# Keys of three quads and masks of three streams in one transfer each, and half the descriptor space

## The chip, the cores and the metric

The kernel runs on one NeuronCore of one Trainium2 chip. The metric is the device time of one execution in microseconds (us). Before the change it is 1109.8 us, the median of three runs (1108.53 to 1110.08).

## The reference

A graph layer on 3,125 nodes of 128 features and 100,000 edges, sorted by destination node; each edge has one of 5 types. For every type and each of 8 heads, a query made from the destination node meets a key made from the source node, a softmax runs over the edges of that type that enter a node, and the source's value is summed with these weights:

```python
for r in range(R):
    mask = edge_types == r
    q = jnp.einsum('eh,khd->ekd', x_dst, W_Q[r])
    k = jnp.einsum('eh,khd->ekd', x_src, W_K[r])
    v = jnp.einsum('eh,khd->ekd', x_src, W_V[r])
    logits = (q * k).sum(-1) / scale + attn_bias[r][None, :]
    masked_logits = jnp.where(mask[:, None], logits, NEG)
    max_v = jax.ops.segment_max(masked_logits, dst, num_segments=n)
    exp_l = jnp.where(mask[:, None], jnp.exp(masked_logits - max_v[dst]), 0.0)
    sum_exp = jax.ops.segment_sum(exp_l, dst, num_segments=n)
    attn = exp_l / (sum_exp[dst] + 1e-12)
    out = out + jax.ops.segment_sum(attn[:, :, None] * v, dst, num_segments=n)
out = out @ out_proj_w.T + out_proj_b      # then LayerNorm(x + out), and LayerNorm(x + that)
```

## The kernel before

The edges are cut into 196 quads of 512 edges. A setup phase (to about 66 us) makes a table of keys and values in HBM, one row per node and type (`KVtab`), a small table of the destination of each edge relative to its quad (`Ktab`, 512 values of bf16 for a quad) and a table of segment masks (`Mtab`, 1,282 values of bf16 for a quad). Then the quads run in 66 turns. A turn takes one quad from each of three streams, quads i, 66 + i and 132 + i of the edge list; the steps of the loops count quads, three to a turn, and `turn_of` and `quad_of` translate. In the last two turns only two streams have a quad of their own.

One quad passes through five engines:

- POOL (`gpsimd_fast`, L1687) issues four indirect gathers, 128 rows of 1 KB of `KVtab` each, into a ring that holds 15 quads (`KR`). Before it begins quad m it waits until the queries of quad m - 3 are expanded (`q_expanded`), and, from quad 15 on, until the quad that stood in that place of the ring has been weighed.
- SP (`sync_fast`) loads, all on one queue and in program order: the keys of a quad (`load_keys`, L750: one row of `Ktab` copied to 128 partitions, ring of three, waits until ScalarE has read the quad three before), the query window (`load_q`, L762, waits until TensorE is done with the quad three before), and the masks of a turn (`load_masks`, L778: for each stream one row of `Mtab` copied to 40 partitions, so 120 partitions in three transfers; a ring of three turns, `MR`; from turn 3 on it waits for VectorE's last scan of the turn three before).
- ScalarE (`keys`, L881 and L885) turns the keys into a one-hot matrix, TensorE (L1794) expands the queries with it, VectorE (L1298, L1312) multiplies with the gathered keys and sums to logits.
- Once a turn, VectorE runs four scans over the 120 rows of stream, type and head (L1375, L1390, L1404, L1288): running maximum, and sums, forward and back, with the masks. ScalarE copies the masks to PSUM for some of them (`put_masks`, L923).
- Ten steps later the values are weighed (VectorE, L665) and collected by TensorE (L1850), and the nodes are added up, projected and normalized.

At the start of the main part SP issues, in this order: the keys of quads 0 to 2, the masks of turns 0 to 2, two blocks of features for later queries (`load_x`), and the first two blocks of query rows from SBUF to HBM (`put_early`, L784, `Qfast<-ring`). Only when the first of these stores has landed may `load_q(0)` read it back as the first query window (it waits for `qf_stored`), and only then can TensorE expand the queries of quad 0. Nothing reorders this: the order is written out by hand, and waits on semaphores tie the engines together.

The program reserves descriptor space in SBUF for the gathers that POOL issues, 16 KB of each partition when nothing is said.

Of the kernel before, what the change touches and what calls it, by code (L numbers as in the profile page):

```python
# [7 lines left out]
R = 5  # L8
H = 8
# [3 lines left out]
NQ = 196  # L13
# [19 lines left out]
MR = 3  # L33
# [9 lines left out]
G = 3  # L43
STREAM = 66
NW = STREAM
# [3 lines left out]
MROW = 641  # L49

F32 = mybir.dt.float32
BF16 = mybir.dt.bfloat16
# [3 lines left out]
ACT = mybir.ActivationFunctionType  # L56
# [3 lines left out]
def low_block(q):  # L60
    return max(16 * q - 30, 0) // 128
# [6 lines left out]
def turn_of(m):  # L68

    if m < 192:  # L70
        return m // G, m % G
    if m < NQ:
        return 64 + (m - 192) // 2, (m - 192) % 2
    return STREAM, m - NQ


def quad_of(m):
    i, g = turn_of(m)
    return STREAM * g + i


def home(m):
# [252 lines left out]
def build(nc, x_t, x_b, w_kv, w_q, w_o, params, edges, natural, firsts, out):  # L335
    ctx = ExitStack()
    with ctx:
        def sb(name, shape, dt=F32):
            return ctx.enter_context(nc.sbuf_tensor(name, shape, dt))
# [4 lines left out]
        def sem(name):  # L344
            return ctx.enter_context(nc.semaphore(name))

        def sems(name, n):
            return [sem(f"{name}{k}") for k in range(n)]
# [6 lines left out]
        RK = nc.dram_tensor("Ktab", [NQP, 512], BF16).ap()  # L355
        MT = nc.dram_tensor("Mtab", [NQP, 2 * MROW], BF16).ap()
# [113 lines left out]
        ab = room.take([4 * C], BF16)  # L470
# [12 lines left out]
        mk = sb("mk", [GH, MR, MROW, 2], BF16)  # L483
        carry = sb("carry", [GH, 64])
        av = sb("av", [128, AR, 4 * C])
        rkb = sb("rkb", [128, 3, 512], BF16)
        qwin = sb("qwin", [128, 3, C])
        xqT = sb("xqT", [128, 2, C])
        ohn = sb("ohn", [128, AR, 4, 32])
# [3 lines left out]
        npid = sb("npid", [128, 1])  # L493
# [28 lines left out]

        x_ready = sem("x_ready")
        kv_in = sems("kv_in", 6)
        rk_in, keys_dist, onehot = sems("rk_in", 3), sem("keys_dist"), sem("onehot")
        qwin_in, tq_stored, xq_in = sems("qwin_in", 3), sems("tq_stored", 2), sems("xq_in", 2)
        qsum, qcut = sem("qsum"), sem("qcut")
        q_expanded, q_times_k, logit = sem("q_expanded"), sem("q_times_k"), sem("logit")
# [1 line left out]
        mask_in, spread_out, kept, turned = sems("mask_in", MR), sem("spread_out"), sem("kept"), sem("turned")  # L530
# [210 lines left out]
        def sync_fast(e):  # L741
            kq = [e.alloc_register(f"kq{m}") for m in range(8)]

            def load_keys(m):
                if m == 0:
                    e.wait_ge(rk_stored, 2 * 16)
                if m >= 3:
                    e.wait_ge(keys_dist, m - 2)
                q = quad_of(m)
                e.dma_start(rkb[:, m % 3, :], RK[q:q + 1, :].partition_broadcast(128)).then_inc(rk_in[m % 3], 16)  # L750

            def load_q(m):
                q = quad_of(m)
                for b in range(low_block(q), last_block(q) + 1):
                    if b in FIRST_Q:
                        e.wait_ge(qf_stored[FIRST_Q.index(b)], 16)
                    else:
                        n = LATER_Q.index(b)
                        e.wait_ge(tq_stored[n % 2], 16 * (n // 2 + 1))
                if m >= 3:  # L760
                    e.wait_ge(q_expanded, m - 2)
                e.dma_start(qwin[:, m % 3, :],  # L762
                            QF[bass.ds(window(e, kq, kbm, m, R, NQ), 128), :]).then_inc(qwin_in[m % 3], 16)

            def load_x(n):
                if n >= 2:
                    e.wait_ge(qsum, 2 * (n - 2) + 2)
                b = LATER_Q[n]
                e.dma_start(xqT[:, n % 2, :], x_t[:, b * 128:(b + 1) * 128]).then_inc(xq_in[n % 2], 16)

            def load_masks(i):
                if i == 0:
                    e.wait_ge(mt_stored, 2 * 16)
                if i >= MR:
                    e.wait_ge(full_sum, TOTAL[i - MR])
                for g in range(G):
                    q = STREAM * g + i
                    e.dma_start(mk[g * R * H:(g + 1) * R * H, i % MR, :, :].rearrange("p e k -> p (e k)"),  # L778
                                MT[q:q + 1, :].partition_broadcast(R * H)).then_inc(mask_in[i % MR], 16)

            def put_early(n):
                e.wait_ge(vset, VSET[f"eb {n}"])
                q = FIRST_Q[n]
                e.dma_start(QF[q * 640:(q + 1) * 640, :].rearrange("(p r) c -> p (r c)", r=R),  # L784
                            eqb[:, n, :, :].rearrange("p r c -> p (r c)")).then_inc(qf_stored[n], 16)

            for m in range(3):
                load_keys(m)
            for i in range(MR):
                load_masks(i)  # L790
            load_x(0)
            load_x(1)
            put_early(0)
            put_early(1)
            load_q(0)
            put_early(2)
            load_q(1)
            put_early(3)
            load_q(2)
            for s in range(plan.steps):  # L800
                n = s // QSTEPS
                if s + 3 < NQ:
                    load_keys(s + 3)
                for m in query_loads(s):
                    load_q(m)
                if s % QSTEPS == 0 and 1 <= n and n + 1 < len(LATER_Q):
                    load_x(n + 1)
                if s in X_IN:
                    k = X_IN[s]
                    e.dma_start(xs[:, 5 * k:5 * k + 5, :].rearrange("p b c -> p (b c)"),  # L810
                                x_b[:, 5 * k * C:(5 * k + 5) * C]).then_inc(xb_in[k], 16)
                if s in plan.total and plan.total[s] + MR <= NW:
                    load_masks(plan.total[s] + MR)
                for o in plan.norm2.get(s, []):
                    b = plan.order[o]
                    e.wait_ge(n2_done, o + 1)
                    n = min(128, N - b * 128)
                    e.dma_start(out[b * 128:b * 128 + n, :], hb[0:n, o % 10, :]).then_inc(out_put[o % 10], 16)
            for o in range(NB - 10, NB):
                e.wait_ge(out_put[o % 10], 16 * (o // 10 + 1))  # L820
            for n in (len(LATER_Q) - 2, len(LATER_Q) - 1):
                e.wait_ge(tq_stored[n % 2], 16 * (n // 2 + 1))
            for k in range(len(X_IN)):
                e.wait_ge(xb_in[k], 16)
# [46 lines left out]

        def scalar_fast(e):
            def keys(m):
                e.wait_ge(rk_in[m % 3], 16 * (m // 3 + 1))
                if m >= 1:
                    e.wait_ge(onehot, m)
                else:
                    e.wait_ge(q_lift, len(FIRST_Q))
                    e.wait_ge(q4_lift, len(FIRST_Q))
                    table_stored(e)  # L880
                e.activation(ab[:, :], rkb[:, m % 3, :], ACT.Abs, bias=npid[:, 0:1]).then_inc(keys_dist, 1)  # L881
                e.wait_ge(keys_dist, m + 1)
                if m >= OR:
                    e.wait_ge(q_expanded, m - OR + 1)
                e.activation(ohr[:, m % OR, :], ab[:, :], ACT.Relu, bias=one[:, 0:1], scale=-1.0).then_inc(onehot, 1)  # L885
# [28 lines left out]

            def put_masks(i):

                e.wait_ge(mask_in[i % MR], 48 * (i // MR + 1))
                e.wait_ge(full_sum, TOTAL[i - 1])
                for lo, hi in ((0, 512), (512, 640)):
                    if lo:  # L920

                        e.wait_ge(spread_out, i + 1)
                    e.activation(LT[0:GH, 512 + lo:512 + hi],  # L923
                                 mk[:, i % MR, 1 + lo:1 + hi, :].rearrange("p e k -> p (e k)").bitcast(F32),
                                 ACT.Copy).then_inc(masks_put, 1)
# [310 lines left out]
        def vector_fast(e):  # L1236
# [127 lines left out]
            def forward(i):  # L1364

                e.wait_ge(turned, i + 1 if i < LASTW else i + 2)
                e.wait_ge(mask_in[i % MR], 48 * (i // MR + 1))
                if i == LASTW:
                    e.wait_ge(mask_in[(i + 1) % MR], 48 * ((i + 1) // MR + 1))
                if i >= 3:  # L1370
                    e.wait_ge(full_max, BACKWARD[i - 3])
                for k, (a, b) in enumerate(forward_runs(i)):
                    if i or k:
                        e.wait_ge(run_max, (FORWARD[i - 1] if i else 0) + k)
                    e.tensor_tensor_scan(  # L1375
                        at_ring(Fb, i, a, b, 0), mask_at(i, 0, a, b, 0), turned_at(i, a, b),
                        at_ring(Fb, i, a - 1, a, 0) if i or k else LOW, ALU.add, ALU.max).then_inc(run_max, 1)
# [633 lines left out]
```

## Time and profile before

| what | value |
|---|---|
| median of 3 runs | 1109.8 us |
| the profiled execution's own time | 1113.78 us |
| its span, first to last instruction | 1111.0 us |
| busy: PE, DVE, ACT, POOL | 86%, 88%, 47%, 69% |
| HWDGE queue of SP (q1) | 79602 packets, 85.54 MB, 25.6% of 16 engines |
| queue of the gathers (q0) | 37632 packets, 102.81 MB, 32.5% of 16 engines |

The busy shares are averages over the whole span. PE is TensorE, DVE is VectorE, ACT is ScalarE; SPq and POOLq are the parts of SP and POOL that issue transfers. POOL's 69% does not count the stretch between two gathers in which its sequencer prepares the next one; the page calls that idle time "issue". The profiled execution took 3.98 us more than the median of the runs; the sums below are made against its rows and then set off from the median.

### The profile page before, as it was taken

How to read it: one execution, taken by the hardware profiler on the slowest of the kernel's cores; microseconds unless marked ns; L12 is line 12 of the kernel's file. 1: busy time of each engine (PE TensorE's matmuls, PEld its weight loads, DVE VectorE, ACT ScalarE, POOL GpSimd, SP SyncE). 2: the span in 40 equal slices, each digit the busy share in tenths (PEclk: the TensorE clock that was granted, in tenths of full speed). 3: DMA queues.
4: the chain of work that ended last, by engine and by line, in shares of the span. 5: the costliest groups of instructions: out<-in, count | busy, mean ns of one | idle time of the engine just before them, and what ended most of it. 6: DMA issues, size and time to landing. Idle time of an engine off the chain costs nothing.

```text
span 1111.0 us, 17147 instructions
## 1 busy us (share of the span) xinstructions
PE 950.6 (86%) x4312; PEld 862.8 (78%) x4312; DVE 980.5 (88%) x1834; ACT 519.6 (47%) x960; POOL 762.3 (69%) x859
## 2 busy tenths in 40 slices
PE   9946589888998998997898988988899969998786
PEld 4525578878987988897797987877788869998786
DVE  2725789899998999899999999999999899999996
ACT  4644444454454454444454444554544444444422
POOL 1046777777777777777777777777777777777750
PEclk9986656566556556555557565566755555555555
DMA  8886566665666656565766665666565656555500
GB/s 322 350 280 203 178 198 196 181 175 160 175 186 184 180 168 176 171 180 165 190 186 178 179 175 165 199 184 175 164 170 168 170 156 176 166 167 164 166 14 13
DMA packets 121368, 198.62 MB, mean 179 GB/s; under 512 B 22845, under 2 KB 79546, under 8 KB 121166
## 3 DMA queue, kind: packets, MB, share of 16 engines
q0 software_dynamic: 37632, 102.81, 32.5%
q1 hardware_dynamic: 79602, 85.54, 25.6%
q10 hardware_dynamic: 4032, 9.13, 2.2%
q8 instruction: 37, 0.61, 0.2%
q14 instruction: 65, 0.53, 0.2%
HBM read 170.49 MB, written 26.89 MB: 178 GB/s over the span
## 4 chain that ended last, share of the span: by engine, by line
DVE 42%; issue 23%; PE 18%; DMA 10%; POOL 4%; DVEq 2%; SPq 1%; ACT 0%; ACTq 0%; POOLq 0%
DMA ring<-KVtab,kvi 8%; DVE LT L1312 6%; DVE pool L1375 6%; PE pp L1850 6%; DVE pool L1404 5%; DVE av L665 4%; DVE pool L1276 4%; PE pp L1794 4%; POOL ring L1687 4%; PE pp L567 3%; DVE pool L1298 3%; DVE Tt L1288 3%; PE pp L1833 2%; DVE Yt L1361 2%; DVE ohn L645 2%
## 5 line engine op out<-in xcount | busy, mean ns | idle before, releaser
L1687 POOL DMA_INDIRECT ring<-KVtab,kvi x784 | 744.8, 950 | 306.0 <-issue 228.1
L1794 PE MATMUL pp<-qwin,pool 128*128 128x128 f32 x1568 | 366.6, 409 | 37.1 <-DVE pool L1298 19.8
L1794 PEld LDWEIGHTS pp<-qwin,pool 128*128 128x128 f32 x1568 | 328.5, 307 | 56.2 <-issue 43.4
L1850 PEld LDWEIGHTS pp<-ohn,av 128*128 128x128 f32 x1464 | 305.2, 313 | 10.6 <-DVE av L665 10.6
L1850 PE MATMUL pp<-ohn,av 128*128 128x32 f32 x1464 | 299.5, 373 | 8.7 <-DVE av L665 8.4
L1833 PEld LDWEIGHTS pp<-sel,pool 120*128 120x128 f32 (+1 forms) x536 | 128.6, 324 | 72.7 <-issue 71.3
L1298 DVE TENSOR_TENSOR pool<-pp,ring 128x512 f32<-128x512 f32 x196 | 133.1, 679 | 55.6 <-DMA ring<-KVtab,kvi 30.6
L1833 PE MATMUL pp<-sel,pool 120*128 120x24 f32 (+1 forms) x536 | 133.0, 396 | 53.8 <-DVE av L665 52.5
L881 ACT ACTIVATE pool<-rkb,npid 128x512 bf16<-128x512 bf16 x196 | 139.7, 713 | 53.7 <-DMA rkb<-Ktab 51.4
L908 ACT ACTIVATE Et<-pool 120x512 f32<-120x512 f32 (+1 forms) x66 | 41.6, 631 | 247.2 <-DVE pool L1276 247.2
L885 ACT ACTIVATE pool<-pool,one 128x512 f32<-128x512 bf16 x196 | 141.5, 722 | 6.4
L1312 DVE TENSOR_REDUCE LT<-pool 128x32 f32<-128x512 f32 x196 | 134.2, 685 | 0.7 <-issue 0.5
L665 DVE TENSOR_TENSOR av<-ring,pp 128x512 f32<-128x512 f32 x183 | 123.7, 676 | 0.0
L1810 PE MATMUL LT<-ident,LM 128*120 128x128 f32 (+1 forms) x268 | 65.9, 395 | 48.2 <-DVE Yt L1361 44.9
L935 ACT ACTIVATE LT<-Tt,tiny 120x512 f32<-120x512 f32 (+1 forms) x63 | 43.5, 690 | 124.8 <-DVE Tt L1288 124.7
L1810 PEld LDWEIGHTS LT<-ident,LM 128*120 128x120 f32 (+1 forms) x268 | 46.3, 201 | 66.1 <-issue 60.0
L1390 DVE TENSOR_TENSOR_SCAN Mt<-LT,pool 120x576 f32<-120x576 bf16 (+1 forms) x63 | 83.5, 1325 | 2.2
L1375 DVE TENSOR_TENSOR_SCAN pool<-mk,pool,LT 120x512 f32<-120x512 bf16 x66 | 82.9, 1256 | 0.0
L1288 DVE TENSOR_TENSOR_SCAN Tt<-LT,pool 120x576 f32<-120x576 bf16 (+1 forms) x63 | 82.7, 1313 | 0.0
L1404 DVE TENSOR_TENSOR_SCAN pool<-LT,pool,Et 120x512 f32<-120x512 bf16 x63 | 80.3, 1274 | 0.2
L943 ACT ACTIVATE pool<-Yt 120x512 f32<-120x512 f32 (+2 forms) x82 | 43.2, 545 | 62.0 <-DVE Yt L1361 62.0
L923 ACT ACTIVATE LT<-mk 120x512 f32<-120x512 f32 x126 | 54.3, 431 | 18.8 <-DVE LM L1322 18.7
(128 smaller groups left out, 738.8 us busy)
## 6 DMA issues: line engine op xcount, KB each, us to landing
rkb<-Ktab SPq DMA_DIRECT2D x196, 128.0 KB
mk<-Mtab SPq DMA_DIRECT2D x201, 100.2 KB
KVtab<-pool SPq DMA_DIRECT2D x25, 640.0 KB, 5.6
ring<-KVtab,kvi POOLq DMA_INDIRECT x784, 2.8
qwin<-Qfast SPq DMA_DIRECT2D x196, 64.0 KB
Qfast<-pool ACTq DMA_DIRECT2D x21, 320.0 KB, 3.6
xs<-in_x_b SPq DMA_DIRECT2D x5, 320.0 KB, 4.4
out<-hb SPq DMA_DIRECT2D x24, 64.0 KB, 2.4
```

Of the source, the lines that this page charges most:

```text
L665: return e.tensor_tensor(weighed_at(f).rearrange("p j (h d) -> p j h d", d=D), kv[:, home(m), :, C:2 * C].rearrange("p j (h d) -> p j h d" ...
L881: e.activation(ab[:, :], rkb[:, m % 3, :], ACT.Abs, bias=npid[:, 0:1]).then_inc(keys_dist, 1)
L885: e.activation(ohr[:, m % OR, :], ab[:, :], ACT.Relu, bias=one[:, 0:1], scale=-1.0).then_inc(onehot, 1)
L1288: e.tensor_tensor_scan(Tt[:, a - base:b - base][:, ::-1], total_mask(i, a, b)[:, ::-1], at_ring(Sb, i, a, b, 64)[:, ::-1], 0.0 if k == 0 e ...
L1298: e.tensor_tensor(prod[:, :].rearrange("p (j c) -> p j c", j=4), pp[2 + m % 2][:, :].rearrange("p (j c) -> p j c", j=4), kv[:, home(m), :, ...
L1312: e.tensor_reduce(LW[:, i % 3, :, g, :], prod[:, :].rearrange("p (j h d) -> p j h d", j=4, d=D), AX.X, ALU.add).then_inc(logit, 1)
L1375: e.tensor_tensor_scan(at_ring(Fb, i, a, b, 0), mask_at(i, 0, a, b, 0), turned_at(i, a, b), at_ring(Fb, i, a - 1, a, 0) if i or k else LOW ...
L1404: e.tensor_tensor_scan(at_ring(Sb, i, a, b, 64), sum_mask(i, a, b), Et[:, a - base:b - base], at_ring(Sb, i, a - 1, a, 64) if i or k else ...
L1687: e.indirect_dma_start(kv[:, home(m), j, :], None, KV, bass.IndirectOffsetOnAxis(kvi[:, 4 * q + j:4 * q + j + 1], 0)).then_inc(kv_in[m % 6 ...
L1794: last = e.matmul(pp[2 + m % 2][:, j * C:(j + 1) * C], ohr[:, m % OR, j * C:(j + 1) * C], qwin[:, m % 3, :], start=True, stop=True)
L1833: last = e.matmul(to[0:m, :, j, :], Wb[:, p:p + 4 * m].rearrange("p (n j) -> p n j", j=4)[:, :, j], sel.rearrange("p g h -> p (g h)"), sta ...
L1850: last = e.matmul(sums_at(f)[:, 0:n], weighed_at(f)[:, j, :], hot_at(f)[:, j, 0:n], start=(j == 0), stop=(j == 3))
```

## The change

Three edits and what goes with them.

Keys: `load_keys` takes a turn in place of a quad and brings the rows of all its quads in one transfer of 128 partitions x 3 rows x 512 values. The buffer `rkb` becomes two turns of three rows where it was three rows. Turn i is loaded after ScalarE has read the last quad of turn i - 2, at the step of that quad (`KEYS_IN`); so 66 transfers of keys in place of 196.

Masks: `load_masks` brings the 120 partitions of a turn in one transfer in place of three. The destination has 120 partitions; the source is written as 3 rows, each repeated 40 times. 67 transfers in place of 201. Those who wait for masks wait for 16 counts in place of 48.

Descriptor space: 8 KB of each partition in place of 16 KB. The ring of gathered quads keeps its fifteen places, `KR` is not touched.

```diff
+def quads_of(i):
+    return [m for m in range(NQ) if turn_of(m)[0] == i]
+
+KEYS_IN = {quads_of(i - 2)[-1]: i for i in range(2, NW)}
...
-        rkb = sb("rkb", [128, 3, 512], BF16)
+        rkb = sb("rkb", [128, 2, G, 512], BF16)
...
-            def load_keys(m):
-                if m == 0:
+            def load_keys(i):
+                if i == 0:
                     e.wait_ge(rk_stored, 2 * 16)
-                if m >= 3:
-                    e.wait_ge(keys_dist, m - 2)
-                q = quad_of(m)
-                e.dma_start(rkb[:, m % 3, :], RK[q:q + 1, :].partition_broadcast(128)).then_inc(rk_in[m % 3], 16)
+                n = len(quads_of(i))
+                if i >= 2:
+                    e.wait_ge(keys_dist, quads_of(i - 2)[-1] + 1)
+                e.dma_start(rkb[:, i % 2, 0:n, :],
+                            RK[i:i + (n - 1) * STREAM + 1:STREAM, :].partition_broadcast(128)).then_inc(rk_in[i % 2], 16)
...
-                for g in range(G):
-                    q = STREAM * g + i
-                    e.dma_start(mk[g * R * H:(g + 1) * R * H, i % MR, :, :].rearrange("p e k -> p (e k)"),
-                                MT[q:q + 1, :].partition_broadcast(R * H)).then_inc(mask_in[i % MR], 16)
+                e.dma_start(mk[:, i % MR, :, :].rearrange("p e k -> p (e k)"),
+                            MT[i:i + 2 * STREAM + 1:STREAM, None, :].broadcast_to([G, R * H, 2 * MROW])).then_inc(
+                                mask_in[i % MR], 16)
...
-            for m in range(3):
-                load_keys(m)
+            for i in range(2):
+                load_keys(i)
...
-                if s + 3 < NQ:
-                    load_keys(s + 3)
+                if s in KEYS_IN:
+                    load_keys(KEYS_IN[s])
...
-                e.wait_ge(rk_in[m % 3], 16 * (m // 3 + 1))
+                i, g = turn_of(m)
+                e.wait_ge(rk_in[i % 2], 16 * (i // 2 + 1))
...
-                e.activation(ab[:, :], rkb[:, m % 3, :], ACT.Abs, bias=npid[:, 0:1]).then_inc(keys_dist, 1)
+                e.activation(ab[:, :], rkb[:, i % 2, g, :], ACT.Abs, bias=npid[:, 0:1]).then_inc(keys_dist, 1)
...
-                e.wait_ge(mask_in[i % MR], 48 * (i // MR + 1))
+                e.wait_ge(mask_in[i % MR], 16 * (i // MR + 1))
...
-    nc = bacc.Bacc("TRN2", target_bir_lowering=False, num_devices=1)
+    nc = bacc.Bacc("TRN2", target_bir_lowering=False, num_devices=1, dynamic_dma_scratch_size=8192)
```

The order on SP's queue changes. At the start of the main part it stood like this (before; `rkb` are the keys, `mk` the masks, `Qfast<-ring` the stores of the first query rows, `qwin` the query windows):

```order
L750 DMA rkb<-Ktab 128x512 [waits rk_stored]
L750 DMA rkb<-Ktab 128x512 x2
L778 DMA mk<-Mtab 40x1282 [waits mt_stored]
L778 DMA mk<-Mtab 40x1282 x8
L769 DMA xqT<-in_x_t 128x128 x2
L784 DMA Qfast<-ring 128x640 [waits vset] x2
L581 TENSOR_LOAD kbm [waits qf_stored0]
L582 ISA
L762 DMA qwin<-Qfast 128x128
L784 DMA Qfast<-ring 128x640 [waits vset]
```

With the change the same place is:

```order
L757 DMA rkb<-Ktab 128x3x512 [waits rk_stored]
L757 DMA rkb<-Ktab 128x3x512
L784 DMA mk<-Mtab 120x1x1282 [waits mt_stored]
L784 DMA mk<-Mtab 120x1x1282 x2
L777 DMA xqT<-in_x_t 128x128 x2
L791 DMA Qfast<-ring 128x640 [waits vset] x2
L588 TENSOR_LOAD kbm [waits qf_stored0]
L589 ISA
L770 DMA qwin<-Qfast 128x128
```

Three loads of keys become two of three times the size, nine loads of masks become three of three times the size, and all of them stay ahead of the first store of query rows, on which the first query window waits.

In the loop, around the first load of masks for a later turn (turn 3), SP's queue before was:

```order
L810 DMA xs<-in_x_b 128x640
L750 DMA rkb<-Ktab 128x512 [waits keys_dist]
L581 TENSOR_LOAD kbm [waits q_expanded,qf_stored3,qf_stored2]
L582 ISA
L762 DMA qwin<-Qfast 128x128
L778 DMA mk<-Mtab 40x1282 [waits full_sum]
L778 DMA mk<-Mtab 40x1282 x2
L750 DMA rkb<-Ktab 128x512 [waits keys_dist]
L582 ISA [waits q_expanded,qf_stored0]
L762 DMA qwin<-Qfast 128x128
L750 DMA rkb<-Ktab 128x512 [waits keys_dist]
L582 ISA [waits q_expanded,tq_stored0,qf_stored1]
```

And with the change:

```order
L817 DMA xs<-in_x_b 128x640
L757 DMA rkb<-Ktab 128x3x512 [waits keys_dist]
L588 TENSOR_LOAD kbm [waits q_expanded,qf_stored3,qf_stored2]
L589 ISA
L770 DMA qwin<-Qfast 128x128
L784 DMA mk<-Mtab 120x1x1282 [waits full_sum]
L589 ISA [waits q_expanded,qf_stored0]
L770 DMA qwin<-Qfast 128x128
L589 ISA [waits q_expanded,tq_stored0,qf_stored1]
L770 DMA qwin<-Qfast 128x128
```

The three loads of masks are one; the loads of keys that stood between the query windows are gone, and one load for a whole turn stands two query windows ahead of the masks' place. No instruction moves on the other four engines.

## Rows read from the trace of the kernel before

**Rows 1.** The waits of the whole run: engine, line, waited for: us, times, longest.

```profile
POOL ring L1687 <- issue: 228.1, 748, 0.3
...
ACT pool L881 <- DMA rkb<-Ktab: 51.4, 46, 15.1
...
DVE pool L1298 <- DMA ring<-KVtab,kvi: 30.6, 25, 5.3
...
PE pp L1794 <- DMA qwin<-Qfast: 15.8, 2, 15.6
...
POOL ring L1687 <- PE pp L1794: 7.8, 16, 3.2
```

**Rows 2.** The gathers, line L1687: ns min/median/max, first and last start.

```profile
L1687 POOL DMA_INDIRECT ring<-KVtab,kvi x784: 942/949/1495, 68.0 to 1053.5; - x196
...
DMA to landing us min/median/max: 2.6/2.8/6.3
```

**Rows 3.** Timeline of POOL at the start of the gathers.

```profile
81.96 0.95 POOL L1687 DMA_INDIRECT ring<-KVtab,kvi  x1 [0.30 <-issue]
86.12 0.95 POOL L1687 DMA_INDIRECT ring<-KVtab,kvi  x1 [3.21 <-PE pp L1794]
87.37 0.94 POOL L1687 DMA_INDIRECT ring<-KVtab,kvi  x1 [0.30 <-issue]
```

**Rows 4.** The chain that ended last, 71 to 87 us: start, us, what.

```profile
71.98 8.85 DMA Qfast<-ring
...
81.77 1.90 DMA qwin<-Qfast
...
83.80 2.06 PE pp L1794 x8
...
86.12 0.95 POOL ring L1687
```

**Rows 5.** Timeline of SP at the start of the main part.

```profile
65.87 1.31 SPq L750 DMA_DIRECT2D rkb<-Ktab  x3
67.22 3.61 SPq L778 DMA_DIRECT2D mk<-Mtab  x9
70.88 1.06 SPq L769 DMA_DIRECT2D xqT<-in_x_t  x2
71.98 1.57 SPq L784 DMA_DIRECT2D Qfast<-ring  x2
81.77 0.36 SPq L762 DMA_DIRECT2D qwin<-Qfast  x1
```

**Rows 6.** Stretches: us, busy (x) of each engine, clock, share of transfers.

```profile
72.00:78.00 6.00, 0.00 (x0) 0.00 (x0) 0.00 (x0) 1.85 (x4) 4.68 (x5) 0.62 0.92 279
```

**Rows 7.** Transfers in 1058 to 1064 us, where only the last three mask loads run.

```profile
DMA packets 150, 0.31 MB, mean 51 GB/s; under 512 B 30, under 2 KB 30, under 8 KB 150
...
q1 hardware_dynamic: 150, 0.31, 17.1%
...
mk<-Mtab SPq DMA_DIRECT2D x3, 100.2 KB
```

**Rows 8.** One load of keys: how many, and its size.

```profile
rkb<-Ktab SPq DMA_DIRECT2D x196, 128.0 KB
```

**Rows 9.** Timeline of SP, TensorE and VectorE around one load of masks.

```profile
549.26 1.91 PE L1794 MATMUL pp<-qwin,pool 128*128 128x128 f32 x8
...
550.19 1.05 SPq L778 DMA_DIRECT2D mk<-Mtab  x3
...
552.64 0.37 SPq L762 DMA_DIRECT2D qwin<-Qfast  x1
...
561.32 1.91 PE L1794 MATMUL pp<-qwin,pool 128*128 128x128 f32 x8
```

**Rows 10.** Timeline of the end: the last masks, and the scans that read them.

```profile
1059.75 1.04 SPq L778 DMA_DIRECT2D mk<-Mtab  x3
...
1072.73 1.66 DVE L1375 TENSOR_TENSOR_SCAN pool<-mk,pool,LT 120x512 f32<-120x512 bf16 x2
```

More of the change, by code:

```diff
@@ L524, in build @@
         kv_in = sems("kv_in", 6)
-        rk_in, keys_dist, onehot = sems("rk_in", 3), sem("keys_dist"), sem("onehot")
+        rk_in, keys_dist, onehot = sems("rk_in", 2), sem("keys_dist"), sem("onehot")
         qwin_in, tq_stored, xq_in = sems("qwin_in", 3), sems("tq_stored", 2), sems("xq_in", 2)
@@ L1366, in forward @@
                 e.wait_ge(turned, i + 1 if i < LASTW else i + 2)
-                e.wait_ge(mask_in[i % MR], 48 * (i // MR + 1))
+                e.wait_ge(mask_in[i % MR], 16 * (i // MR + 1))
                 if i == LASTW:
-                    e.wait_ge(mask_in[(i + 1) % MR], 48 * ((i + 1) // MR + 1))
+                    e.wait_ge(mask_in[(i + 1) % MR], 16 * ((i + 1) // MR + 1))
                 if i >= 3:
```

## The prediction

> **What bounds the kernel now.** I read the waits of the whole run first [rows 1]. POOL stands out: of its idle time between gathers nearly all, 228.1 us in 748 pieces of at most 0.3 us, is "issue", which nobody causes; TensorE made it wait in 16 places, 7.8 us in all, of which one is 3.2 us. So POOL issues gathers back to back. Their line gives the pace [rows 2]: 784 gathers, the first at 68.0 and the last at 1053.5 us. The one real gap is at the start [rows 3]: after twelve gathers (three quads) POOL stood still until 86.12 us, 3.21 us in place of the usual 0.30. Without these 2.9 us the pace is (1053.5 - 68.0 - 2.9) / 783 = 1.255 us a gather, and 5.02 us a quad, without a break for 966 us. VectorE, at 88%, follows closely, and it waited for gathers 30.6 us in all [rows 1]; that is its slack against POOL. The time is therefore: when POOL may go on after its twelfth gather, plus 772 gathers, plus an end of about 57 us behind the last one. What happens to keys and masks counts only where it moves one of these three.
>
> What sets the first of them is shown by the chain [rows 4], and the reader should follow it back: POOL at 86.12 waits for TensorE's first expansion (83.80, 2.06 us), this for the first query window (81.77, 1.90), and this for the first store of query rows, which SP issued at 71.98 and which took 8.85 us to land. Ahead of that store on the same queue stand the keys and the masks [rows 5]: three loads of keys from 65.87 and nine of masks from 67.22. In 72 to 78 us the transfer engines were busy 0.92 of the time [rows 6]: the store was queued behind the masks.
>
> **The masks: how many engines carry one load.** In 1058 to 1064 us only the three mask loads of the last turn run, 3 x 40 = 120 rows, but 150 packets, 30 of them small [rows 7]. The 30 are the completion marks, one from each engine that took part: 10 engines a load, four rows each. 10 is the largest number up to 16 that divides 40. The changed load has 120 partitions on one side and, as the diff writes it, 3 rows outermost on the other. If a share must be a whole part of both sides, the largest number is 3: three engines with 40 rows each, thirteen with none. If only the partitions count it is 15 engines with 8 rows. No row of before has two different counts, so the trace leaves this open; I take 3. The Trainium skill, "DMA: Bandwidth & Descriptors", section "Why a DMA increments its semaphore by 16 and not by 1", says that the slowest dimension of each access pattern is looked at and the largest number up to 16 is taken that divides both, and that these are always the lowest-numbered engines on SP's queue. By that rule it is 3, and always the same three; rows 7 agree with it for 40 and 40. The same page's rules for authors advise to join many small transfers, which by itself would speak for the change.
>
> **What a row costs.** In rows 7 the queue kept engines busy for 17.1% of 16 x 6.00 us = 16.4 us, so 0.137 us for each of the 120 rows of 2.5 KB, or 53 us for a MB.
>
> **The start, before and after.** Before, nine mask loads put 9 x 4 = 36 rows on each of ten engines; after, three loads put 3 x 40 = 120 rows on each of three. The store behind them needs all of its engines, so it lands with the slowest: 84 rows more, 84 x 0.137 = 11.5 us. The keys ahead of it: one load is 128 KB, 8 KB an engine [rows 8]; before three, after the same as six. 24 KB more at 53 us a MB is 1.3 us. The issue of six loads less on SP (9 took 3.61 us [rows 5]) saves nothing, since the queue and not SP holds the store; one load of keys less is issued ahead of the first masks, 1.31 / 3 = 0.4 us. Sum: 11.5 + 1.3 - 0.4 = 12.4 us. From below: before, part of the wait was the gathers' share of the engines, and POOL stops gathering at about 83 us, so the last rows run alone, and a row alone can take less than 0.137 since that includes the marks and the overlap of issue; at 0.10 the 84 rows are 8.4 us, and I put the lower end at 8. From above: while gathers run, 36 rows went by between about 67.5 and 77 us if the store's 8.85 us are read that way, 0.20 to 0.23 us a row; until 83 us that leaves some 55 of 120 rows for later, and the sum becomes 15, at 0.20 throughout 17. I take 12, by the price of the row, and keep 8 to 17. While this goes on POOL stands still, and it has no reserve with which to catch up: all of it goes through to the end.
>
> **The rest of the run.** Keys: ScalarE waited 51.4 us for them, 46 times, the longest 15.1 at the start [rows 1]. These waits go, since keys now come a turn ahead, but ScalarE is 47% busy, TensorE waits for its turn anyway, and POOL does not get faster: 0, at best -1 at the end of the run, at worst 0. Masks: one load now takes 40 x 0.137 = 5.5 us on three engines, up to 40 x 0.20 = 8 us with gathers between, against 12 rows before. What is queued behind it is the next query window. Masks are issued at 550.19, a window at 552.64, and TensorE uses that window at 561.32 [rows 9]: 11.1 us from the masks to the use, against 5.5 to 8 plus the 1.90 us of a window [rows 4]. It fits, by 1 to 4 us; and VectorE and POOL stand behind it with their own reserve. The masks themselves are loaded three turns, some 43 us, before their use. A gather's rows wait on three engines for a mask row now and then, 0.14 us each, some tenths on a landing of 2.8 us [rows 2]; VectorE's 30.6 us of slack covers 64 turns of 0.3 us = 19 us. POOL's pace: 0, bounds -0 and +8. The end: the last masks are issued at 1059.75 and read at 1072.73 [rows 10]: 13 us of room for 5.5 + 2.
>
> **The descriptor space.** Gathers land 2.8 us after issue and come every 1.25 us, so two or three are under way. In 784 gathers the durations lie at 942/949/1495 ns [rows 2]: whatever happens when the space has been gone round once leaves no step. Half of it: 0. From above, if POOL had to stand for one landing once a turn, 66 x 2.8 = 185 us; from below nothing, for a smaller space gives no time back. I take 0, since no row shows a wait for space. The Trainium skill (same page, "Terms") has 16 bytes for a descriptor, and its section on the descriptor swizzle 9 for each engine in a transfer to 128 partitions; by these, 8 KB would hold an estimated 8192 / 16 / 9 = 56 gathers.
>
> **Sum.** Profiled: 1113.78 + 12 = 1125.8 us; off the median, 1109.8 + 12 = 1121.8, and I say 1122 us.
>
> **The rivals.**
>
> Wide masks: the load runs over 15 engines, or over changing ones. Then each engine carries 3 x 8 = 24 rows at the start in place of 36, -12 x 0.137 = -1.6 us, keys +1.3, the issue up to -2: 1107.5 to 1110, the change not slower. It decides at the first store of query rows: if that lands within 9 us, this is it. For it: on the SBUF side 120 divides well. Against it: nothing in the diff divides the other side by more than 3. 18%: 8 faster, 10 within 0.2%.
>
> Masks crowd the loop: on three engines a gather or a window is late once a turn, and VectorE uses up its slack and delays TensorE and then POOL. It begins where a turn loses over 30.6 / 64 = 0.5 us; 0.2 us beyond that is 12 us, together with the start 1134; if windows came 1 us late at each turn, 64 us more, 1186. For it: the fit of 1 us in the worst case above. Against it: reserve behind each of them. 12%, most of it below 1136.
>
> The space binds: a row of POOL would show gaps on POOL's own account. Each 0.01 us a gather is 8 us, and one landing once a turn the 185 us above. 4%, 1130 and up; against it stand 784 even durations.
>
> One engine carries a whole load: 360 rows at the start, 324 x 0.137 = 44 us, 1154. 3%.
>
> **How the numbers follow.** Forecast 63%, its own range 1118 to 1127 by 8 and 17 us. With the rivals: faster by over 0.2% 8%, within 0.2% 10%, slower 82%; 0.2%, or 2.2 us, is about what a measurement of this kernel can tell. For the range, the upper half of the wide masks' case and the lower half of the crowded loop: 1109 to 1134.
>
> **What would show it.** In the changed profile the last mask load alone has, by itself, 123 packets, 3 of them marks, and its queue's total falls from 79602 by 130 x 16 marks of keys and 2010 - 201 of masks, 3,889. The first store of query rows lands some 20 us after issue, not 8.85; POOL's stop after the twelfth gather is 13 to 16 us long, not 3.21; the first scan of the loop and all else keep their distance to it; the pace of POOL stays at 1.25 us, and so does the end. ScalarE's waits for keys are gone. Wrong would be: a store that lands in 9 us (wide masks), a POOL that waits in the middle for TensorE, or gathers that are more than 1.26 us apart.

## The result and the profile after the change

The changed kernel takes 1122.74 us, the median of 6 runs (1120.59 to 1124.19); the kernel before, run beside it, 1109.43 us (6 runs, 1107.60 to 1110.08). The ratio is 1.0122, 95% interval 1.0108 to 1.0136: 1.2% slower. The forecast was 1122 us.

Read first what every count of transfers says. These lines of the page of the changed kernel are its span, the queue of the gathers, SP's queue, and two entries of its list of transfers (how many, KB of one):

```profile
span 1121.8 us, 16883 instructions
...
q0 software_dynamic: 37632, 102.81, 38.2%
q1 hardware_dynamic: 75713, 85.52, 25.4%
...
rkb<-Ktab SPq DMA_DIRECT2D x64, 384.0 KB
mk<-Mtab SPq DMA_DIRECT2D x67, 300.5 KB
```

SP's queue has 79602 - 75713 = 3,889 packets less, which is, to the packet, 130 loads of keys less at 16 completion marks each, and 201 marks of masks (67 x 3) where there were 2010 (201 x 10). (The list leaves out the keys of the last two turns, which have two quads.) So a load of masks leaves on three engines. The last one shows it alone, 10 us in which nothing else moves: 120 rows and 3 marks, where before there were 150 packets with 30 marks [rows 7]. The queue kept engines busy for 9.5% of 16 x 10 us = 15.2 us, 0.127 us a row.

```profile
DMA packets 123, 0.31 MB, mean 31 GB/s; under 512 B 3, under 2 KB 3, under 8 KB 123
## 3 DMA queue, kind: packets, MB, share of 16 engines
q1 hardware_dynamic: 123, 0.31, 9.5%
```

The gathers' queue moved the same bytes but was busy for 38.2% and not 32.5% of the engines' time: 0.325 x 16 x 1111.0 / 37632 = 0.154 us a packet before and 0.382 x 16 x 1121.8 / 37632 = 0.182 after. Between 200 and 1000 us the median packet of a gather takes 0.16 us as before, but the slowest hundredth over 1.5 us and not over 0.65. So a few of them wait long, probably in the three crowded engines; which engine a packet was on was not read. The kernels below with masks on ten engines all have 0.153 to 0.158 us a packet, the one with nothing but the masks joined 0.167. What that costs is read from the waits of the whole run (engine, line, waited for: us, times, longest):

```profile
POOL ring L1695 <- issue: 228.7, 750, 0.3
...
DVE pool L1306 <- DMA ring<-KVtab,kvi: 40.0, 16, 6.5
PE pp L1802 <- DMA qwin<-Qfast: 28.7, 2, 25.5
POOL ring L1695 <- PE pp L1802: 15.3, 9, 12.5
...
ACT pool L889 <- DMA rkb<-Ktab: 5.9, 2, 5.1
```

Against [rows 1]: POOL's own account is the same (228.7 in 750 pieces; 228.1 in 748). Its waits for TensorE went from 7.8 to 15.3 us, and one of them is 12.5. VectorE's for gathers went from 30.6 to 40.0. ScalarE's for keys fell from 51.4 to 5.9. The long wait is the stop after the twelfth gather. POOL's timeline there (start, us, what, idle before it):

```profile
80.09 0.95 POOL L1695 DMA_INDIRECT ring<-KVtab,kvi  x1 [0.30 <-issue]
93.56 0.95 POOL L1695 DMA_INDIRECT ring<-KVtab,kvi  x1 [12.53 <-PE pp L1802]
94.82 0.94 POOL L1695 DMA_INDIRECT ring<-KVtab,kvi  x1 [0.30 <-issue]
```

Before, it was 3.21 us [rows 3]. The chain of waits behind it, and SP's timeline of the same place:

```profile
68.52 5.69 SPq L777
...
74.26 0.96 SPq L777
...
75.27 12.98 DMA Qfast<-ring
...
89.22 1.88 DMA qwin<-Qfast
...
91.24 2.06 PE pp L1802 x8
...
93.56 0.95 POOL ring L1695
```

```profile
63.67 0.92 SPq L757 DMA_DIRECT2D rkb<-Ktab  x2
64.64 3.84 SPq L784 DMA_DIRECT2D mk<-Mtab  x3
68.52 6.70 SPq L777 DMA_DIRECT2D xqT<-in_x_t  x2
75.27 1.60 SPq L791 DMA_DIRECT2D Qfast<-ring  x2
```

The reader should compare this with [rows 4, 5]. The store of query rows lands 12.98 us after it was issued, not 8.85. That is only part of the delay: the two loads of features ahead of it, which took SP 1.06 us to issue before, took 6.70. SP itself stood behind its three loads of masks, and so issued the store late. From the first issue of features to the landing it is 68.52 to 88.25, 19.7 us, against 70.88 to 80.83, 10.0 us before. Counted from the first load of keys it is 24.6 against 15.0, 9.6 us more. The packets of the masks themselves, told by their size, ran from 68.8 to 77.2 us before and from 67.4 to 86.6 us now.

The share of transfers in three stretches shows how the burst thins out to few engines (us; busy of PE, PEld, DVE, ACT, POOL; clock, share, GB/s):

```profile
72.00:78.00 6.00, 0.00 (x0) 0.00 (x0) 0.00 (x0) 2.39 (x5) 4.48 (x6) 0.50 0.83 174
78.00:84.00 6.00, 0.00 (x0) 0.00 (x0) 0.00 (x0) 0.00 (x0) 2.43 (x3) 0.50 0.64 230
84.00:90.00 6.00, 0.00 (x0) 0.00 (x0) 0.00 (x0) 0.00 (x0) 0.00 (x0) 0.50 0.11 42
```

In the third, POOL has stopped and 0.11 of 16 engines is 1.8 engines on the average: the last rows of masks. After 93 us the kernel runs as before. The gathers of the changed kernel:

```profile
L1695 POOL DMA_INDIRECT ring<-KVtab,kvi x784: 942/949/1471, 66.1 to 1063.0; - x196
```

The account of the two spans: the stop, +9.3; from the first gather to the last without the stop 984.3 us against 982.3, +2.0 (some gathers took longer than 0.95 us to issue); from the last gather to the end 58.8 against 57.4, +1.4; and the first gather came 1.9 us earlier, probably chance: it lies anywhere between 65.5 and 68.0 us in the profiles of this study. Sum +10.8, the difference of the spans. The medians differ by 13.3: the profiled execution of before took 4.4 us more than its median (1109.43), that of the changed kernel 1.5 us more. Without the 1.9 us of setup the account gives 12.7.

### The profile page after: what moved, and what is told of

It is laid out like the page before. It is cut to its first block, busy times and chain, and to the rows that moved or that the text cites. A ratio compares the mean times of both kernels' runs of the same rounds, so it can differ in the third digit from the quotient of the medians.

```text
span 1121.8 us, 16883 instructions
## 1 busy us (share of the span) xinstructions
PE 954.1 (85%) x4312; PEld 868.7 (77%) x4312; DVE 979.4 (87%) x1834; ACT 518.5 (46%) x960; POOL 763.9 (68%) x859
## 3 DMA queue, kind: packets, MB, share of 16 engines
q0 software_dynamic: 37632, 102.81, 38.2%
q1 hardware_dynamic: 75713, 85.52, 25.4%
## 4 chain that ended last, share of the span: by engine, by line
DVE 45%; issue 24%; DMA 13%; PE 11%; DVEq 3%; POOL 3%; SPq 1%; ACT 0%; POOLq 0%; ACTq 0%
DMA ring<-KVtab,kvi 11%; DVE LT L1320 7%; DVE pool L1383 6%; DVE av L672 5%; DVE pool L1412 5%; DVE pool L1306 4%; DVE pool L1284 3%; PE pp L574 3%; PE pp L1858 3%; DVE Yt L1369 3%; DVE Tt L1296 3%; POOL ring L1695 3%; DVE ohn L652 2%; DVE Mt L1398 2%; DVE aggT L1261 2%
## 5 line engine op out<-in xcount | busy, mean ns | idle before, releaser
L1695 POOL DMA_INDIRECT ring<-KVtab,kvi x784 | 746.5, 952 | 313.8 <-issue 228.7
L1858 PEld LDWEIGHTS pp<-ohn,av 128*128 128x128 f32 x1464 | 309.1, 317 | 9.7 <-DVE av L672 9.6
L1858 PE MATMUL pp<-ohn,av 128*128 128x32 f32 x1464 | 303.4, 377 | 7.1 <-DVE av L672 7.0
```

Source lines behind the costliest of these rows:

```text
L1695: e.indirect_dma_start(kv[:, home(m), j, :], None, KV, bass.IndirectOffsetOnAxis(kvi[:, 4 * q + j:4 * q + j + 1], 0)).then_inc(kv_in[m % 6 ...
L1858: last = e.matmul(sums_at(f)[:, 0:n], weighed_at(f)[:, j, :], hot_at(f)[:, j, 0:n], start=(j == 0), stop=(j == 3))
```

## Experiments

Every kernel was run in turn with the kernel before on one chip: 1 to 4 on one (there the kernel before took 1111.49 us), 5 to 8 on a second (1109.51), 9 and 10 on a third (1108.90). So the ratios are to be compared, and not the times. The columns of the table are read from each trace: span, first gather, POOL's stop after the twelfth, first to last gather less that stop, last gather to the end.

| kernel | ratio [95%] | span | first | stop | run | end |
|---|---|---|---|---|---|---|
| before | 1 | 1111.0 | 68.0 | 3.2 | 982.3 | 57.4 |
| changed | 1.0122 [1.0108, 1.0136] | 1121.8 | 66.1 | 12.5 | 984.3 | 58.8 |
| 1 masks only | 1.0367 [1.0340, 1.0394] | 1150.7 | 67.2 | 10.8 | 1008.2 | 64.4 |
| 2 keys only | 1.0035 [1.0024, 1.0045] | 1111.4 | 65.8 | 3.5 | 980.9 | 61.2 |
| 3 space only | 0.9993 [0.9982, 1.0005] | 1105.6 | 65.5 | 1.1 | 981.6 | 57.3 |
| 4 four engines | 1.0072 [1.0053, 1.0092] | 1118.1 | 66.1 | 8.9 | 983.6 | 59.6 |
| 5 changed, first masks late | 1.0055 [1.0040, 1.0070] | 1115.5 | 65.8 | 0.3 | 990.6 | 58.8 |
| 6 before, first masks late | 0.9976 [0.9966, 0.9986] | 1106.9 | 66.7 | 0.3 | 981.8 | 58.1 |
| 8 keys only, weights after | 1.0011 [1.0000, 1.0023] | 1108.5 | 66.6 | 3.5 | 981.5 | 56.9 |
| 9 as 8, first masks late | 0.9988 [0.9977, 0.9998] | 1107.0 | 67.5 | 0.3 | 981.4 | 57.7 |
| 10 as 6, weights after | 0.9990 [0.9979, 1.0000] | 1106.5 | 66.8 | 0.3 | 981.1 | 58.3 |

My theory was the prediction's: three engines carry a load of masks, and the only price is paid at the start. Rivals: the loop pays too, the keys or the space do, or the number of transfers and not that of engines counts.

### 1. Masks in one transfer, nothing else

```diff
 # the kernel before, with load_masks of the changed kernel, and waits for 16 counts in place of 48
-                for g in range(G):
-                    q = STREAM * g + i
-                    e.dma_start(mk[g * R * H:(g + 1) * R * H, i % MR, :, :]..., MT[q:q + 1, :].partition_broadcast(R * H))
+                e.dma_start(mk[:, i % MR, :, :]..., MT[i:i + 2 * STREAM + 1:STREAM, None, :].broadcast_to([G, R * H, 2 * MROW]))
```

> The kernel before with the masks of a turn in one transfer; keys per quad and 16 KB of descriptor space as before. My theory (one load on three engines holds the first store of query rows): 1121 to 1123 us, with POOL's stop after the twelfth gather at 11 to 13 us, as in the changed kernel. Rival (the keys of two turns ahead of the masks, or the halved space, make up a good part): the stop stays under 10 us and the time under 1119.

Measured: 1153.03 us, ratio 1.0367 [1.0340, 1.0394]. The stop came nearly as expected (10.8 us), and with it 30 us that nothing in my theory had. The waits of this kernel, and its line of the chain that ended last, say where:

```profile
ACT pool L880 <- DMA rkb<-Ktab: 343.9, 69, 22.9
...
DVE pool L1403 <- ACT Et L907: 49.8, 44, 2.9
POOL ring L1686 <- PE pp L1793: 46.5, 36, 10.8
```

```profile
DMA rkb<-Ktab 37%; DVE Tt L1287 7%; PE pp L567 3%; SPq L776 3%; ACT pool L880 3%; POOL ring L1686 3%; ACT Et L907 2%; DVE pool L1297 2%; DVE LT L1311 2%; PE pp L1849 2%; DVE pool L1374 2%; DVE av L665 2%; DMA Qfast<-ring 1%; DVE pool L1403 1%; DVE pool L1275 1%
```

ScalarE waits 344 us for keys, against 51 [rows 1], and POOL stands longer than usual before 32 gathers beside the stop, 27 us in all. Loads of keys are 37% of the chain that ended last; in the kernel before and in the changed one they are not among its first fifteen entries. SP's timeline of a turn:

```profile
502.40 0.73 SPq L776 DMA_DIRECT2D mk<-Mtab  x1
503.18 0.46 SPq L750 DMA_DIRECT2D rkb<-Ktab  x1
503.92 0.34 SPq L762 DMA_DIRECT2D qwin<-Qfast  x1
```

The keys of a quad are issued right behind the masks, as in the kernel before, need all sixteen engines, and so end behind 40 rows on each of three: the six loads of keys in 500 to 535 us landed in 9.5 us at the median. ScalarE runs its work in program order, so while it waits for keys the exponentials of the softmax (`Et`) wait too, and VectorE's scan (L1403) waits for them: 49.8 us in 44 places, where it waited 0.4 us once in the kernel before (first line) and in the changed one (second). VectorE, at 88% the busiest engine of the kernel before, has little time to give. SP in its turn loads the next masks only when VectorE's last scan (`Tt`, L1287) is done, and the next keys stand behind these masks; that closes a ring, and the chain above goes round in it. So in the loop, too, three engines cost time: 26 us of the run, 7 of the end.

```profile
DVE pool L1404 <- ACT Et L908: 0.4, 1, 0.4
DVE pool L1412 <- ACT Et L916: 0.4, 1, 0.4
```

The changed kernel does not pay them: its keys are issued ahead of the masks and four to six quads before their use, not three. Which of the two counts was not separated. The two edits are not a sum: the joined masks cost 41 us where the keys come quad by quad, and beside keys by the turn 9 to 12 (13.3 less the 3.9 or the 1.2 us that the keys' edit costs in experiments 2 and 8).

### 2. Keys of a turn in one transfer, masks in three

```diff
 # the changed kernel, with load_masks of the kernel before, and waits for 48 counts in place of 16
-                e.dma_start(mk[:, i % MR, :, :]..., MT[i:i + 2 * STREAM + 1:STREAM, None, :].broadcast_to([G, R * H, 2 * MROW]))
+                for g in range(G):
+                    q = STREAM * g + i
+                    e.dma_start(mk[g * R * H:(g + 1) * R * H, i % MR, :, :]..., MT[q:q + 1, :].partition_broadcast(R * H))
```

> The changed kernel with the masks of a turn in three transfers again; keys of a turn in one, space 8 KB. My theory: 1108 to 1111 us, POOL's stop 3 to 5 us, ScalarE's waits for keys under 10 us and nothing gained by that. Rival (fewer waits for keys help the loop): below 1107. Rival (keys ahead or space cost): 1113 or more.

Measured: 1115.54 us, ratio 1.0035 [1.0024, 1.0045]; the ratio on 1109.4 us is 1113.3, above the 1108 to 1111 that I expected. The stop is 3.5 us, the run 980.9; ScalarE waits for keys 5.0 us once. The start is that of the kernel before, so it is the masks that stop POOL in the changed kernel. But the end is 61.2 us long, 3.8 more than before. The timeline there:

```profile
1051.15 3.08 POOL L672 TENSOR_TENSOR ring<-ring,av 128x512 f32<-128x512 f32 x3
...
1052.16 4.21 DVE L1285 SCALAR_TENSOR_TENSOR pool<-Mt,clamp,carry 120x64 f32<-120x64 f32 x1
1054.19 2.08 POOL L1707 TENSOR_TENSOR pool<-xs,beb 128x128 f32<-128x128 f32 x5
```

One short instruction of VectorE takes 4.21 us, while POOL, its gathers done, multiplies and adds without a gap. In the changed kernel the same instruction takes 0.27 us beside POOL's multiplications:

```profile
1064.58 3.09 POOL L672 TENSOR_TENSOR ring<-ring,av 128x512 f32<-128x512 f32 x3 [0.66 <-ACT av L992]
...
1066.47 0.27 DVE L1284 SCALAR_TENSOR_TENSOR pool<-Mt,clamp,carry 120x64 f32<-120x64 f32 x1
```

### 3. The descriptor space alone

```diff
 # the kernel before
-    nc = bacc.Bacc("TRN2", target_bir_lowering=False, num_devices=1)
+    nc = bacc.Bacc("TRN2", target_bir_lowering=False, num_devices=1, dynamic_dma_scratch_size=8192)
```

> The kernel before with 8 KB of descriptor space and nothing else. My theory: no change, 1109 within 2 us, pace of the gathers 1.255 us. Rival (the 2 us that the changed kernel's loop lost come from the space): 1111 to 1112, pace 1.257 or more.

Measured: 1110.65 us, ratio 0.9993 [0.9982, 1.0005]. No cost of the space can be told from nothing. The shorter stop of this one profile (1.1 us) also tells how much the stop varies: 1.1 to 3.5 us in the profiles with masks on ten engines ahead of the first store.

### 4. Four engines, number of transfers kept

```diff
 # the kernel before
-                                MT[q:q + 1, :].partition_broadcast(R * H)).then_inc(mask_in[i % MR], 16)
+                                MT[q:q + 1, None, :].broadcast_to([4, 10, 2 * MROW])).then_inc(mask_in[i % MR], 16)
```

The same bytes, packets and transfers; only the source is written as 4 times 10 repeats.

> The kernel before, still three mask transfers a turn with the same rows and bytes, but the source of each written as 4 times 10 repeats of its row, in place of 40. If the number of engines is the largest that divides the outermost counts of both sides, it is 4, ten rows each, 90 rows at the start in place of 36: the last turn's loads alone have 132 packets, and the time is 1109.4 plus about 54/84 of the 12.5 us of the stop that three engines make, 1115 to 1118. Rival (the number of transfers or the form of the instruction costs, not the engines): 1108 to 1111.

Measured: 1120.32 us, ratio 1.0072 [1.0053, 1.0092], which is 1117.4 on 1109.4 us and so within 1115 to 1118. The last three loads alone, in 1067 to 1080 us:

```profile
DMA packets 132, 0.31 MB, mean 24 GB/s; under 512 B 12, under 2 KB 12, under 8 KB 132
```

12 marks for three loads: four engines each. So the way in which the source is written decides: 40 and 40 give 10, 40 and 4 give 4, 120 and 3 give 3. No join is needed for a loss; it comes from the engines. (Joined masks on ten engines were not run.) It also prices a row a second time: nine loads put 90 rows on an engine in place of 36, and the stop grew from 3.21 to 8.86, 0.105 us a row. But the stop also depends on when the first gather comes; from the first load of keys to the landing of the store it is 21.9 us here (62.62 to 84.57), 7.0 more than before, 0.129 a row. In the changed kernel that way grew by 9.6 us; less 0.9 for keys by the prediction's own reckoning, that is 8.7 for 84 rows, 0.104. The end grew by 2.2 us and ScalarE's waits for keys to 228 us: the loop's cost is under way here.

### 5. The changed kernel, its first masks behind the third query window

```diff
 # the changed kernel
             for i in range(2):
                 load_keys(i)
-            for i in range(MR):
-                load_masks(i)
             load_x(0)
...
             load_q(2)
+            for i in range(MR):
+                load_masks(i)
             for s in range(plan.steps):
```

> The changed kernel with the three mask loads of the start moved behind the third query window; the masks of a turn still come over three engines. My theory: the start cost is only those loads ahead of the first store. POOL's stop is gone (under 0.5 us), the store lands within 6 us of its issue, and about 12 us fall off the changed kernel's 1.2% over before: ratio 1.000 to 1.004. Rival (the first scan, which needs the masks, now holds the rest; or the three engines cost in the loop): ratio 1.006 or more.

Measured: 1116.06 us, ratio 1.0055 [1.0040, 1.0070], between the 1.000 to 1.004 that I expected and the rival's 1.006. The stop is gone (0.3 us), and with it half of the loss, but the run is 6.3 us longer. POOL and SP show why:

```profile
103.82 0.94 POOL L1695 DMA_INDIRECT ring<-KVtab,kvi  x1 [8.16 <-PE pp L1802]
```

```profile
76.63 3.26 SPq L784 DMA_DIRECT2D mk<-Mtab  x3
80.18 6.91 SPq L770 DMA_DIRECT2D qwin<-Qfast  x2
87.15 0.42 SPq L757 DMA_DIRECT2D rkb<-Ktab  x1
87.85 6.57 SPq L770 DMA_DIRECT2D qwin<-Qfast  x1
```

The 120 rows of three engines now stand ahead of the fourth window and those after it, SP waits in their issue for 7 us as it did in that of the features, and POOL stops a few quads later for 8.2 us. Here, too, the cost follows the burst on the queue.

### 6. The kernel before, its first masks in that place

The nine loads of masks stand behind the third query window, as in experiment 5.

> The kernel before with the nine mask loads of the start moved behind the third query window. My theory: before's own stop of 1 to 3 us goes and nothing else changes: ratio 0.997 to 0.999. Rival (POOL is not the pace; another engine takes over): 1.000.

Measured: 1106.93 us, ratio 0.9976 [0.9966, 0.9986]. With ten engines the same move costs nothing further on: the stop is 0.3 us and the run 981.8. This kernel is faster than both.

### 7. Keys only, a second profile

The same kernel as in experiment 2, profiled once more.

> A second profile of the kernel with keys of a turn in one load and masks in three (e2_keys_only), which took 0.35% longer than before with an end of 61.2 us behind the last gather in place of 57.4, where one instruction of VectorE took 4.21 us in place of 0.27 while POOL weighed. If this is caused by the earlier keys and POOL's earlier weighing, the end is 61 us again with the same long instruction; if it was a chance of one execution, the end is about 57.5.

Measured: 1113.56 us in one run. The end is 61.3 us, and VectorE's instruction of line 1285 again takes over 4 us (4.23) beside POOL's weighing. So the 4 us are not the chance of one execution.

### 8. Keys only, ScalarE's last copy of weights after its last keys

```diff
 # the kernel of experiment 2
-            keep_weights(61)
             exp_shift(63)
             keep_turned(63)
+            keep_weights(61)
```

> The kernel with keys of a turn in one load and masks in three, with ScalarE's copy of the weights of turn 61, on which POOL's first weighing waits, moved behind its work on turn 63. If the collision of POOL's weighing with VectorE's short instruction costs the 4 us, they go: the end behind the last gather is 57 to 58 us and the ratio to before 1.000. Rival (the 0.35% are of the keys in the loop or of the start): ratio 1.003 still.

Measured: 1110.29 us, ratio 1.0011 [1.0000, 1.0023], end 56.9 us. POOL's weighing now begins behind that instruction of VectorE:

```profile
1052.79 0.27 DVE L1285 SCALAR_TENSOR_TENSOR pool<-Mt,clamp,carry 120x64 f32<-120x64 f32 x1
...
1054.65 3.09 POOL L672 TENSOR_TENSOR ring<-ring,av 128x512 f32<-128x512 f32 x3 [2.13 <-ACT av L993]
```

So most of what the keys' edit costs by itself is this meeting of the two engines; 0.1% is left beside it, which may be nothing. Why they meet so badly there, and not in the changed kernel, is open; see the last section.

### 9 and 10. Both repairs together

Experiment 9 is experiment 8 with the first masks moved as in 5; experiment 10 is experiment 6 with ScalarE's reordering of 8.

> The changed kernel with three edits: masks in three transfers of 40 partitions as before, the first nine of them behind the third query window (as in the kernel before with its masks moved), and ScalarE's copy of the last weights after its last two keys (which took the 4 us at the end away). Theory (the edits act on different places and add: 0.9976 for the moved masks, 1.0011 for keys a turn at a time with that order of ScalarE): POOL's stop is under 1 us, ScalarE waits for keys under 10 us, ratio 0.996 to 1.000, time 1105 to 1109. Rival (the keys' 3 x 128 KB ahead of the first store take the place of the masks): stop 2 us or more, ratio 1.001 or above.

> The kernel before with its first nine masks behind the third query window, and ScalarE's copy of the last weights after its last two keys. Theory (that order of ScalarE matters only where the earlier keys let it run ahead): as with the moved masks alone, ratio 0.996 to 0.999 and an end of 57 to 59 us. Rival (the copy of weights ahead of the keys cost something here too, or costs something when late): an end 2 us shorter, ratio 0.995 or less; or longer, ratio 1.000 or more.

Measured: 1107.95 us, ratio 0.9988 [0.9977, 0.9998], and 1108.27 us, 0.9990 [0.9979, 1.0000]; the ends are 57.7 and 58.3 us. Both ratios are where the theory put them; ScalarE's waits for keys in experiment 9 are 11.3 us, just over the 10 expected. They tell no more: all three kernels with late masks on ten engines (6, 9 and 10) stand 0.1 to 0.25% below the kernel before, and none of them can be told from the others. Keys by the turn bring nothing even when ScalarE's waits for them fall from 53 (experiment 10) to 11 us (experiment 9). Of what was measured, the kernel before with its first masks late (experiment 6) is the one to keep.

## Why the prediction was right, and where it was not

**What bounds the kernel: right.** POOL had no reserve; a stop goes through to the end: take away 2.9 us of it (experiment 6) and the ratio falls by 0.24%, 2.7 us; add 5.7 (experiment 4) and the span is 7 us longer, though its first gather came 2 us earlier. It is not the whole of it: in experiment 1 VectorE, waiting 49.8 us for exponentials, held the kernel up, and POOL's waits came with that.

**Engines of a load: right.** Three, by 123 packets, 3,889 packets less, and experiment 4. The Trainium skill, "DMA: Bandwidth & Descriptors", section "Why a DMA increments its semaphore by 16 and not by 1", takes the largest number up to 16 that divides the slowest dimension of both sides; 40 with 40, 4 with 40 and 3 with 120 gave 10, 4 and 3 here, as by that rule.

**The start: right in kind, too large in size.** For the start 12.4 us were summed, and a stop of 13 to 16 us was expected. The stop was 12.53 us, 9.3 more than before, and the store landed 9.6 us later, counted from the first load of keys. The times of the masks' packets tell which term was off. The 36 rows of an engine went by in 8.4 us before and the 120 in 19.1: 10.7 us for 84 rows, 0.128 each, near the 0.137 that I took and the same as the 0.127 of a row alone. The first of them came 0.85 us later after the first load of keys (3.77 us, not 2.92), as reckoned for the keys. What I had taken as unchanged is the piece behind the last row: the store landed 3.6 us after it before and 1.7 us after it now, 2.0 us less. That is the failed term, put at nothing without a reason. Perhaps thirteen of the sixteen engines had done their share of the store by then; no run shows it. My bound of 0.10 for a row was right for the landing (0.104) only because this piece is in it. And all of it is one pair of profiles: in the kernels with ten engines the 360 rows went by in 7.0 to 9.2 us, so that the price of a row is good to some 0.02 us; by the same count experiment 1 gives 0.118 and experiment 4 0.143.

**"The issue saves nothing, since the queue and not SP holds the store": half wrong.** Behind the three loads of masks SP stood for 5.69 us at the next transfer; the store was issued only then and landed 13 us later, not some 20. The sum is unchanged, since it is the same wait seen from two ends, but the row that I named as proof (a store of 20 us) would have misled.

**The rest of the run: 0 taken, about +3 found.** 2.0 us from the first gather to the last, nearly all of it longer gathers (746.5 us busy, not 744.8), and 1.4 at the end. VectorE multiplied 7.2 us behind the end of a quad's last gather at the median and not 5.3. That lies in the bound of 8. The time came out at 1122.74 because the start was about 3 us smaller than summed and the rest 3 us larger: part of the match is luck.

**Why the changed loop did not pay for the masks: not seen.** I asked what stands behind the masks in the changed order and found a window with room to spare, which held. I did not ask what the keys' edit did for that. By experiment 1 the masks alone cost 41 us, 33 of them in the loop and the end: the crowded loop of the rivals was there, and the keys' edit removed it. It went through the keys behind the masks, ScalarE's order of work and VectorE, and not through a window or a gather, as I had put it. I had priced the keys' edit at "0, at best -1". By itself it brought nothing and cost 0.1 to 0.35% (1.0011 and 1.0035); beside the joined masks it is worth 27 us (1.0367 less 1.0122, of which experiment 3 leaves nothing for the space).

**The space: right**, 0.9993 [0.9982, 1.0005]. **Wide masks, one engine a load, the space binds**: each excluded, by 3 marks and by experiment 3.

## What to carry to other kernels

Before transfers are joined, look at how the joined one is written on both sides: fewer engines for the same bytes is a longer queue for everything behind it, here 9 to 10 us at a start whose first store waits for its slowest engine, and 33 more (26 in the loop, 7 at the end) where the loads of each step stood behind the burst. Count packets and marks of such a load while it runs alone; that settles the number of engines. What is not needed soon belongs behind the first transfer that somebody waits for, and two edits of one queue should be priced each with and without the other.

## What the runs showed that I had not expected

- **SP stands when few engines hold its rows.** With 3 x 40 rows on each of three engines, the issue of the next transfer took 5.69 us and not 0.4; in experiment 5 two windows behind the masks took 6.9 us and the one after the next keys 6.6, and in experiment 4 the nine loads of masks themselves 6.22, against 3.61 on ten engines [rows 5]. Nine loads over ten engines, 36 rows each, did not do this. How much the queue takes before it stops was not measured.
- **An instruction of VectorE that runs 15 times its length.** In experiments 2 and 7 an instruction of 0.27 us took 4.2, from within POOL's first multiplication to just after the start of the last of the nine instructions that POOL ran back to back; in the changed kernel and in experiment 8 it took 0.27. The Trainium skill, "SBUF — State Buffer", section "Who interferes with whom", has one pair of ports shared by VectorE and GpSimd, held for a whole instruction by the one that starts first; an instruction of VectorE with two inputs from SBUF meets an instruction of GpSimd that reads SBUF there. This one reads two tiles of SBUF (`Mt`, `carry`), and the next, which reads `Mt` and a tile of PSUM, took its usual 0.67 us. But by that rule VectorE would wait for at most the multiplication under way, some 1.03 us (3.08 for three); the trace of experiment 2 shows a wait over seven more instructions of POOL, and that of the changed kernel none, though there, too, the instruction started (at 1066.47) while POOL multiplied. What decides it was not found.
